# Layer 3's mix as products of upper and lower parts, with new tile and instruction orders

## The edit

The mix of layer 3 takes upper and lower parts: three float32r matmuls for each chunk in place of one float32 matmul. ScalarE writes the upper parts of the values (h4_hi_a and h4_hi_b lend their room) and of the attention, GpSimd the lower parts of the values, VectorE the lower part of the attention. The outputs of the score reductions that nobody reads went to junk_a and junk_b; they now go to x1, x2 or x3 of the next layer. The assignment of PSUM banks and the order of the pieces of a turn on all engines are new.

```diff
-        junk_a = sb("junk_a", [P, F])
-        junk_b = sb("junk_b", [P, F])
+        att_hi3 = sb("att_hi3", [P, H, P], F32R)
+        att_lo3 = sb("att_lo3", [P, H, P], F32R)
...
+            def mix_head(dst, val_hi, val_lo, att_hi, att_lo):
+                pe.matmul(dst, val_hi, att_hi, start=True, stop=False)
+                pe.matmul(dst, val_hi, att_lo, start=False, stop=False)
+                return pe.matmul(dst, val_lo, att_hi, start=False, stop=True)
...
-                if g3:
-                    pe.wait_ge(val3b_bias_done, g3.count())
-                    pe.wait_ge(att3_copy_done, g3.count())
...
-                    for f in range(C):
-                        mm = pe.matmul(ps_mix3b[:, f * P:(f + 1) * P], val3b[:, f * P:(f + 1) * P], att3[:, 2 + f // 2, :], start=True, stop=True)
-                    mm.then_inc(mix3b_done, 1)
...
-                        mm = pe.matmul(ps_mix3a[:, f * P:(f + 1) * P], val3a[:, f * P:(f + 1) * P], att3[:, 0 + f // 2, :], start=True, stop=True)
...
+                if g3:
+                    pe.wait_ge(att3_lo_done, g3.count())
+                    pe.wait_ge(val3a_lo_done, g3.count())
+                    for f in range(C):
+                        mm = mix_head(ps_mix3a[:, f * P:(f + 1) * P], h4_hi_a[:, f * P:(f + 1) * P], h4_lo_a[:, f * P:(f + 1) * P], att_hi3[:, 0 + f // 2, :], att_lo3[:, 0 + f // 2, :])
+                    mm.then_inc(mix3a_done, 1)
+
+                if g3:
+                    pe.wait_ge(val3b_lo_done, g3.count())
+                    for f in range(C):
+                        mm = mix_head(ps_mix3b[:, f * P:(f + 1) * P], h4_hi_b[:, f * P:(f + 1) * P], h4_lo_b[:, f * P:(f + 1) * P], att_hi3[:, 2 + f // 2, :], att_lo3[:, 2 + f // 2, :])
                     mm.then_inc(mix3b_done, 1)
...
+                if g3:
+                    act.wait_ge(val3a_bias_done, g3.count())
+                    act.activation(h4_hi_a[:], val3a[:], ACT.Copy).then_inc(val3a_hi_done, 1)
...
+                if g3:
+                    act.wait_ge(val3b_bias_done, g3.count())
+                    act.activation(h4_hi_b[:], val3b[:], ACT.Copy).then_inc(val3b_hi_done, 1)
...
+                if g4:
+                    pool.wait_ge(val3a_hi_done, g4.count())
+                    pool.tensor_tensor(h4_lo_a[:], val3a[:], h4_hi_a[:].bitcast(F32), ALU.subtract).then_inc(val3a_lo_done, 1)
...
+                if g4:
+                    dve.tensor_tensor(att_lo3[:].rearrange("p h n -> p (h n)"), ps_att3[:], att_hi3[:].rearrange("p h n -> p (h n)").bitcast(F32), ALU.subtract).then_inc(att3_lo_done, 1)
...
-                    dve.tensor_tensor_reduce(junk_a[:], h0[:], v_b[0][:, 0, :], 1.0, 0.0, ALU.mult, ALU.add, s0[:, g0.slot, 0:1]).then_inc(dots0a_done, 1)
...
+                    dve.tensor_tensor_reduce(x1[:, g1.slot, :], h0[:], v_b[0][:, 0, :], 1.0, 0.0, ALU.mult, ALU.add, s0[:, g1.slot, 0:1]).then_inc(dots0a_done, 1)
```

More of the change, by code:

```diff
@@ L371, in turn @@
-                if g0 and g0.first:
-                    sp.dma_start(h3[0:O, :], wfc).then_inc(consts_loaded, 16)
[L374 to L379, removed]
+                if g2 and g2.first:
+                    sp.dma_start(a4_b[:], a1.rearrange("n x -> x n").broadcast_to([P, 2 * F])).then_inc(a1_load_done, 16)
@@ new lines, in turn @@
+                if g2 and g2.first:
+                    sp.dma_start(val3a[:], in_chunks(w1)[:, 0, :]).then_inc(w1_loaded, 16)
+                if g2 and g2.first:
+                    sp.dma_start(att3[:].rearrange("p h n -> p (h n)"), in_chunks(w1)[:, 3, :]).then_inc(w1_loaded, 16)
+                if g2 and g2.first:
+                    sp.dma_start(val3b[:], in_chunks(w1)[:, 1, :]).then_inc(w1_loaded, 16)
+                if g2 and g2.first:
+                    sp.dma_start(bias3[:], in_all_partitions(as3.rearrange("h f -> (h f)"), HF)).then_inc(rows3_loaded, 16)
@@ new lines, in turn @@
+                if g2 and g2.first:
+                    with nc.allow_non_contiguous_dma(reason="64 floats, once"):
+                        ins = sp.dma_start(afc_f[:], afc.rearrange("x (k o) -> o (x k)", k=2))
+                    ins.then_inc(consts_loaded, 16)
+                if g2 and g2.first:
+                    sp.dma_start(h3[0:O, :], wfc).then_inc(consts_loaded, 16)
+                if g2 and g2.first:
+                    sp.wait_ge(pool_setup_done, 2)
+                    sp.wait_ge(v0_dots_done, 8)
+                    sp.dma_start(x3[:].rearrange("p c n -> p (c n)").rearrange("p (c n) -> p c n", n=HF), in_chunks(w3)[:, 0:2, :]).then_inc(w3x_load_done, 16)
@@ new lines, in turn @@
+                if g2 and g2.first:
+                    sp.wait_ge(v1_dots_done, 8)
+                    sp.dma_start(a4_b[:].rearrange("p k n -> p (k n)"), in_all_partitions(ad3.rearrange("h f -> (h f)"), HF)).then_inc(rows3_loaded, 16)
+                if g2 and g2.first:
+                    sp.wait_ge(pool_setup_done, 5)
+                    sp.dma_start(sc3[:].rearrange("p h n -> p (h n)"), in_chunks(w3)[:, 3, 0 * F:1 * F]).then_inc(w3_loaded, 16)
+                if g2 and g2.first:
+                    sp.dma_start(val3a[:], in_chunks(w3)[:, 2, 0 * F:1 * F]).then_inc(w3_loaded, 16)
@@ L381, in turn @@
+                if g2 and g2.first:
+                    sp.dma_start(val3b[:], in_chunks(w3)[:, 2, 1 * F:2 * F]).then_inc(w3_loaded, 16)
                 if g2 and g2.first:
@@ L385, in turn @@
                 if g3 and g3.first:
+                    sp.wait_ge(v3_dots_done, 32)
+                    sp.dma_start(x3[:], in_chunks(w4)[:, 0:4, :]).then_inc(w4x_load_done, 16)
+                if g3 and g3.first:
+                    sp.wait_ge(pool_setup_done, 8)
+                    sp.dma_start(val3a[:], in_chunks(w4)[:, 4, :]).then_inc(w4_loaded, 16)
+                if g3 and g3.first:
                     sp.wait_ge(pool_setup_done, 10)
                     sp.dma_start(sc3[:].rearrange("p h n -> p (h n)"), in_chunks(w4)[:, 6, :]).then_inc(w4_loaded, 16)
[L389 to L392, removed]
+                if g3 and g3.first:
+                    sp.dma_start(val3b[:], in_chunks(w4)[:, 5, :]).then_inc(w4_loaded, 16)
+                if g3 and g3.first:
+                    sp.dma_start(bias3[:], in_all_partitions(b3, HF)).then_inc(b3_load_done, 16)
+                if g3 and g3.first:
+                    sp.dma_start(bias4[:], in_all_partitions(b4, F)).then_inc(b4_load_done, 16)
+                if g3 and g3.first:
+                    sp.dma_start(a4_b[:, 1, :], in_all_partitions(ad4.rearrange("h f -> (h f)"), F)).then_inc(rows4_loaded, 16)
                 if g3 and g3.first:
@@ L446, in turn @@
                     sp.dma_start(x0[:, g0.slot, :], g0.row(x)).then_inc(x_load_done[g0.slot], 16)
[L448 to L461, removed]
+                if g0:
+                    if g0.has_past(2):
+                        sp.wait_ge(mask_nat_done, g0.count(back=2))
+                    sp.dma_start(adj_i[:, g0.slot, :], g0.row(adj)).then_inc(adj_load_done[g0.slot], 16)
+                if g7:
+                    sp.wait_ge(out_sum_done, g7.count())
+                    sp.dma_start(g7.row(out), x3[:, g7.ring, :]).then_inc(out_store_done[g7.ring], 16)
             in_turns(B, turn)
@@ L492, in mix, with keep_warm @@
                 return pe.matmul(dst[:], att_lo[:], val_hi[:], start=False, stop=True)
+            def mix_head(dst, val_hi, val_lo, att_hi, att_lo):
+                pe.matmul(dst, val_hi, att_hi, start=True, stop=False)
+                pe.matmul(dst, val_hi, att_lo, start=False, stop=False)
+                return pe.matmul(dst, val_lo, att_hi, start=False, stop=True)
+            def keep_warm(dst, n):
+                for _ in range(n):
+                    pe.transpose(dst[:, 0:P], eye[:], eye[:])
             def score_rows():
@@ L501, in turn @@
             def turn(g0, g1, g2, g3, g4, g5, g6, g7):
[L502 to L522, removed]
+                if g3:
+                    product(ps_prod3b, hT_hi3, hT_lo3, 0, w_hi[3], w_lo[3], 0, 1, C)
+                if g3:
+                    product(ps_prod3a, hT_hi3, hT_lo3, 0, w_hi[3], w_lo[3], 0, 0, C)
+                if g3:
+                    product(ps_prod3a, hT_hi3, hT_lo3, 1, w_hi[3], w_lo[3], 1, 0, C)
+                if g5:
+                    pe.wait_ge(att4_lo_done, g5.count())
+                    if g5.has_next(3):
+                        pe.wait_ge(x2_sum_done, g5.count(back=-3))
+                    mix(ps_y4, att_hi4, att_lo4, val_hi4, val_lo4).then_inc(mix4_done, 1)
+                if g3:
+                    pe.wait_ge(d3_lo_done, g3.count())
+                    pe.wait_ge(s3_spread_done, g3.count())
+                    pe.matmul(ps_z3[:], stat[:], mov[:].rearrange("p h n -> p (h n)"), start=True, stop=True).then_inc(z3_sum_done, 1)
+                if g3:
+                    product(ps_prod3b, hT_hi3, hT_lo3, 1, w_hi[3], w_lo[3], 1, 1, C)
+                if g3:
```

(195 more changed lines are left out.)

640 lines of the change are left out of this document (252 added, 388 removed).

## The program it belongs to

```python
def gat_layer(x, mask, W, a_src, a_dst, bias, concat):
    xl = (x @ W).reshape(B, N, H, F)
    asrc = jnp.einsum('bnhf,hf->bnh', xl, a_src)
    adst = jnp.einsum('bnhf,hf->bnh', xl, a_dst)
    e = jax.nn.leaky_relu(asrc[:, :, None, :] + adst[:, None, :, :], NEG_SLOPE)
    e = jnp.where(mask[..., None], e, NEG_INF)
    attn = jax.nn.softmax(e, axis=1)
    out = jnp.einsum('bsdh,bshf->bdhf', attn, xl)   # the mix
    ...
    return out + bias
...
h = jax.nn.elu(gat_layer(x, mask, W1, att_src1, att_dst1, b1, concat=True))
h = gat_layer(h, mask, W2, att_src2, att_dst2, b2, concat=False)
```

## The kernel as it stood

| What | Value |
|---|---|
| Time, median of 3 | 3225.02 us (3224.83 to 3225.05) |
| The profiled execution: its time, its span | 3222.88 us, 3221.1 us |
| TensorE (PE) busy | 3134.9 us, 97% |
| TensorE weight loads (PEld) | 2626.2 us, 82% |
| VectorE (DVE) | 2647.4 us, 82% |
| ScalarE (ACT) | 2526.8 us, 78% |
| GpSimd (POOL) | 1659.0 us, 52% |
| Chain of waits, PE's share | 96% |
| Granted TensorE clock, mean | 0.99 |

### Its profile

How to read it: one execution, slowest core, us unless ns; L and a number is a source line. 1 busy time by engine, 2 the same in 40 slices (tenths; PEclk the granted TensorE clock), 3 DMA queues, 4 the chain that set the end, 5 groups by cost and what they waited for, 6 DMA issues and landing times.

```text
span 3221.1 us, 55704 instructions
## 1 busy us (share of the span) xinstructions
PE 3134.9 (97%) x17312; PEld 2626.2 (82%) x17312; DVE 2647.4 (82%) x8429; ACT 2526.8 (78%) x6552; POOL 1659.0 (52%) x2967
## 2 busy tenths in 40 slices
PE   2899999999999999999999999999999999999997
PEld 2688888888888888888888888888888888888886
DVE  7688888888888888888888888888888888888885
ACT  3778878887887887887887887788788788788784
POOL 5455555555555555545545555555555555554552
PEclk8899999999999999999999999999999999999998
DMA  3000000000000000000000000000000000000000
GB/s 129 22 27 26 23 27 24 25 27 23 27 27 23 26 27 23 26 27 23 26 23 27 26 23 27 24 26 27 23 26 27 23 26 27 23 26 26 25 19 17
DMA packets 60071, 88.91 MB, mean 28 GB/s; under 512 B 6624, under 2 KB 23136, under 8 KB 59776
## 3 DMA queue, kind: packets, MB, share of 16 engines
q1 hardware_dynamic: 59776, 85.35, 8.4%
HBM read 51.77 MB, written 33.55 MB: 26 GB/s over the span
## 4 chain that ended last, share of the span: by engine, by line
PE 96%; DVE 2%; ACT 1%; POOL 0%; DMA 0%; issue 0%; SPq 0%; DVEq 0%; ACTq 0%
PE ps_bank L476 22%; PE ps_bank L478 22%; PE ps_bank L477 22%; PE ps_bank L601 4%; PE ps_bank L669 4%; PE ps_bank L680 4%; PE ps_bank L612 4%; PE ps_bank L497 2%; PE ps_bank L490 2%; PE ps_bank L491 2%; PE ps_bank L492 2%; PE ps_bank L660 2%; PE ps_bank L618 2%; PE ps_bank L703 1%; DVE sb_h L1144 1%; DVE sb_h L1133 1%
## 5 line engine op out<-in xcount | busy, mean ns | idle before, releaser
L1078 POOL TENSOR_TENSOR sb_val_lo<-sb_h,sb_val_hi 128x512 fp32r<-128x512 f32 x128 | 165.1, 1290 | 669.5 <-DVE sb_s L1378 661.5
L476 PE MATMUL ps_bank<-sb_w_hi,sb_hT_hi 128*128 128x512 f32 x1024 | 422.2, 412 | 0.0
L476 PE MATMUL ps_bank<-sb_w_hi,sb_mix_hi 128*128 128x512 f32 x1024 | 415.7, 406 | 1.9 <-DVE sb_mix_lo L1213 1.6
L478 PE MATMUL ps_bank<-sb_w_hi,sb_hT_lo 128*128 128x512 f32 x1024 | 404.7, 395 | 0.0
L478 PE MATMUL ps_bank<-sb_w_hi,sb_mix_lo 128*128 128x512 f32 x1024 | 404.6, 395 | 0.0
L477 PE MATMUL ps_bank<-sb_w_lo,sb_hT_hi 128*128 128x512 f32 x1024 | 404.0, 395 | 0.0
L477 PE MATMUL ps_bank<-sb_w_lo,sb_mix_hi 128*128 128x512 f32 x1024 | 403.8, 394 | 0.0
L1094 POOL TENSOR_TENSOR sb_h<-sb_x,sb_h 128x512 f32<-128x512 f32 x128 | 163.9, 1281 | 274.7 <-ACT sb_h L853 274.7
L897 ACT ACTIVATE sb_h<-ps_bank 128x512 f32<-128x512 f32 x128 | 76.6, 598 | 247.6 <-PE ps_bank L478 247.6
L476 PE MATMUL ps_bank<-sb_w_hi,sb_h_hi_b 128*128 128x512 f32 x512 | 234.4, 458 | 0.0
L478 PEld LDWEIGHTS ps_bank<-sb_w_hi,sb_mix_lo 128*128 128x128 f32 x1024 | 191.9, 187 | 47.1
(11 more groups left out here) (246 smaller groups left out, 10497.5 us busy)
## 6 DMA issues: line engine op xcount, KB each, us to landing
sb_x<-in_x SPq DMA_DIRECT2D x128, 256.0 KB, 2.7
out<-sb_x SPq DMA_DIRECT2D x128, 256.0 KB, 2.0
sb_adj_i<-in_adj SPq DMA_DIRECT2D x128, 64.0 KB, 2.1
sb_x<-in_w SPq DMA_DIRECT2D x3, 1024.0 KB, 5.7
sb_sc<-in_w SPq DMA_DIRECT2D x3, 256.0 KB, 6.3
sb_att<-in_w SPq DMA_DIRECT2D x3, 256.0 KB, 6.1
sb_val3a<-in_w SPq DMA_DIRECT2D x3, 256.0 KB, 5.9
sb_val3b<-in_w SPq DMA_DIRECT2D x3, 256.0 KB, 6.2
```

Source lines behind the costliest of these rows:

```text
L476: pe.matmul(dst[:], a, wh[:, k, q * F:(q + 1) * F], start=(k == 0), stop=False)
L478: return pe.matmul(dst[:], b, wh[:, k, q * F:(q + 1) * F], start=False, stop=(k == n - 1))
L1078: pool.tensor_tensor(val_lo2[:], h2[:], val_hi2[:].bitcast(F32), ALU.subtract).then_inc(val2_lo_done, 1)
```

## Measured

New time over old: 1.0459, so slower.

The kernel after the change takes 3373.36 us (median of 4 runs, 3371.92 to 3374.49) against 3225.03 us before: ratio 1.0459, 95% interval 1.0446 to 1.0472, 148 us slower.

The account below looks back on a forecast made before the run. The prediction took TensorE to bound the kernel; the mix's 0.82 us more a graph gave 105 us over 128 graphs, with nothing added for splits, discards or order, hence 3330 us, range 3240 to 3380 us.

Parts of the forecast that it names:

- TensorE bounds the kernel: Whole turn: TensorE busy for all of about 25.06 us, VectorE 21.14, ScalarE 20.39, GpSimd 13.28, so only TensorE's cost counts.
- The splits: New splits: about 1.2 us a turn more on ScalarE, 0.7 VectorE, 2.6 GpSimd; all stay under 23 us, not binding.
- Redirecting the unread outputs: Score reductions' discarded outputs: sending them elsewhere was claimed to cost nothing.
- The new mix costs TensorE 0.82 us more a graph: Layer 3's mix on TensorE: 2.60 us a graph in place of 1.78, 105 us more over 128 graphs.
- The price of an instruction: Each new mix matmul: score product's 0.064 us plus 0.044 us for loading 128 weight columns, not 72: 0.108 us.
- The way to the other side: Mix: load hides under matmuls, 0.064 us each, gaining 0.24 us a graph, 3194 us; faster by over 0.2% given 0.15.
- The new order moves the time by some 10 us either way: Start and end of the kernel: the new order could shift them by some 10 us; no steady-state idle time to fill.
- a few tenths of a us a turn: Steady turn: possible added time if the new order brings a piece too early.
- A turn of 25.06 us: Length of one turn as read from the profile window before the change, with TensorE busy for all of it.

## Looking back

### Why the prediction was right in direction and short in size

The prediction gave 3330 us (3240 to 3380), 105 us more than before; measured were 3373.36 us, 148 us more. The main cause is the one it named, the 8 more TensorE instructions a graph in the mix of layer 3, at 0.111 us each (111 to 113 us in two experiments). The other 37 us come from the rest of the change, mostly its new order as far as the traces show, to which it had given no term in its sum; that the time still lies in the range is owed to the range's width. Point by point:

- **TensorE bounds the kernel, so only its work counts: right for the mix, but not the whole of it.** After the change TensorE is busy for 25.31 of the 25.31 us of a turn, and ScalarE, VectorE and GpSimd, which took over the splits, for 20.85, 21.13 and 15.27 us. The splits were sized well: 1.2, 0.7 and 2.6 us a turn on ScalarE, VectorE and GpSimd were predicted, and each has 1.3, 0.8 and 2.6 us more. Redirecting the unread outputs cost nothing: the reductions take 0.69 us each before and after. Yet in each turn TensorE waits 0.12 us for a piece of ScalarE, which its busy time doesn't show.
- **The new mix costs TensorE 0.82 us more a graph, 105 us in all, since each of its 24 short matmuls takes as long as its load of 128 weight columns: right, and slightly small.** This is the main cause of the measured outcome. The mix went from 1.78 to 2.63 us a graph, 24 instructions in place of 16 at the same 0.111 us. With the mix alone put back to float32 the kernel took 3260.63 us, 113 us less. With 24 such instructions alone put into the old kernel it took 3334.52 us, 111 us more than before.
- **The price of an instruction, 0.108 us, from the score product's 0.064 us plus 44 ns for the longer load: right, 0.111 us measured.** The 44 ns compared the score product's load (145 ns) with one beside 512 moving columns (189 ns); the loads of the old mix itself, beside 128 moving columns, took 193 ns and would have given 0.112 us. That the load sets the price is shown by changing one side at a time. With 72 weight columns in place of 128 the same instructions took 0.065 us and the kernel 3233.24 us; with 96, 0.085 us. With 256 moving columns in place of 128 they took 0.120 us. The Trainium skill ("TensorE: Matmul & The Clock Gate", section "LDWEIGHTS (loading the stationary operand)") states that a load takes the number of its weight columns over 1.2, in ns. By that rule the estimates for 72, 96 and 128 columns are 60, 80 and 107 ns. The spacings of 65, 85 and 111 ns measured here lie 4 to 5 ns above them; the loads' own durations in the traces, 146, 167 and 194 ns, are much longer, though they grow with the columns at nearly the same rate.
- **The way to the other side, that the load hides under the matmul and the mix gets faster: it did not happen.** It was priced with the score product's 0.064 us, and that row holds for 72 weight columns alone.
- **The new order moves the time by some 10 us either way: this step failed, its term was too small.** With the mix back in float32 and everything else new, the kernel still took 37 us more than before (3260.63 against 3223.81 us). Turn by turn the traces show where. The steady turn is 24.467 against 24.289 us, 0.178 us longer, which is 23 us over 128 turns; 0.118 us of it is the wait of TensorE for ScalarE's scaling of layer 1's attention ahead of its transpose. That is the order and not the load of the splits: ScalarE had itself been idle 0.47 us just before, waiting for TensorE's transpose of layer 2's attention, and the new order leaves 0.93 us between the two transposes where the old one left 1.51 us. At the start, VectorE's new order begins the score vectors of layer 0 at 20.7 us in place of 7.9 us, and the first sum of layer 3's scores comes at 117.1 us in the kernel after and 117.3 us with the float32 mix, in place of 103.5 us: some 14 us. The last 2 us are at the end. Both causes are read from the traces; no run put the transpose or VectorE's first pieces back alone. The prediction had named "a few tenths of a us a turn" as possible and then left it out of the sum; that possibility is what came about.
- **A turn of 25.06 us: misread, without effect on the sum.** The window chosen was longer than a turn, which was 24.289 us; since TensorE was busy for all of either, the reading on the bound stood.

The two spans differ by 151.6 us. This is made up of: 8 more instructions and their joints with the neighbours, 0.84 us a turn, about 108 us; order and splits in the steady turn, about 22 us; the start 14 us; the end, where the last two turns took 27.3 us each against 23.7 us, the remaining 8 us. In these two turns the granted clock was 0.87 and 0.81, against 1.00 and 0.86 in the kernel before; what that is worth was not isolated.

### What to carry to other kernels

Splitting a float32 matmul into three float32r products has to be priced by the number of instructions and the columns of each load: with 128 weight columns and 128 moving, each product cost as much as half of a float32 matmul (0.111 us), so three took the place of two and lost. With 256 moving columns for each load such a product carried twice the columns for 0.120 us; what the full float32 matmul costs at that width no run here shows, so the comparison has to be measured there. Take the price of a short matmul from a row with the same number of weight columns, not only the same number of moving ones, and when the order of a tuned pipeline changes too, give the waits of its new neighbours and the start a term in the sum.

### What the runs showed of the hardware that was not expected

The spacing of back-to-back float32r matmuls of 128 moving columns at the full granted clock, by the number of weight columns (128 rows deep in each case; means over 90 turns from the starts in the traces):

| Weight columns | Moving columns | One load, ns | Start to start, us |
|---|---|---|---|
| 32 | 128 | 109 | 0.060 |
| 72 | 128 | 146 | 0.065 |
| 96 | 128 | 167 | 0.085 |
| 128 | 128 | 194 | 0.111 |
| 128 | 256 | 193 | 0.120 |

From 72 to 128 columns the spacing grows by 0.8 ns a column; from 32 to 72 it grows by 5 ns in all. The rows for 32 and 96 columns are of one run each. A load's own time is some 50 to 85 ns longer than the spacing, so the durations of successive loads overlap in the trace, and a duration is no price by itself; the difference between two durations was a good one (27 ns from 96 to 128 columns, against 26 ns in the spacing).

The Trainium skill ("TensorE: Matmul & The Clock Gate", section "Back-to-back issue gap") gives about 81 ns for each pair of a load and a matmul of 128 columns in a sustained stream. The float32r pairs here took 111 ns with 128 weight columns and 65 ns with 72, so for them the measurement decides.

And a wait of TensorE can be invisible in its busy time: the transpose of layer 1's attention was late by 0.12 us in every turn while TensorE showed 25.31 of 25.31 us busy; the spacing of starts, and the weight load's row, show it.
